# Graph attention on one core: order of the weights' spread, the lane maxima and the one-hots

**Profiler page.** How to read it: one execution, slowest core, us unless ns; L and a number is a source line. 1 busy time by engine, 2 the same in 40 slices (tenths; PEclk the granted TensorE clock), 3 DMA queues, 4 the chain that set the end, 5 groups by cost and what they waited for, 6 DMA issues and landing times. The chain is left out here.

```text
span 3411.3 us, 47940 instructions
## 1 busy us (share of the span) xinstructions
PE 3157.5 (93%) x13945; PEld 2068.9 (61%) x13945; DVE 1344.3 (39%) x3224; ACT 1382.1 (41%) x2450; POOL 878.9 (26%) x935
## 2 busy tenths in 40 slices
PE   5888999969999997699999799999999999999998
PEld 4775555548888885577777555555555555555554
DVE  6991110125666666698999710101100000000012
ACT  4870000224455555677777622222322222222233
POOL 2110000037777760677777300000000000000000
PEclk9999999976777877899999899999999999999999
DMA  2556667623333320666666466666676667766674
GB/s 65 205 206 254 279 281 300 267 63 79 83 81 80 80 67 31 174 181 184 178 178 178 149 262 280 276 286 281 279 288 271 278 281 295 296 271 279 286 297 171
DMA packets 163350, 709.63 MB, mean 208 GB/s; under 512 B 36427, under 2 KB 129482, under 8 KB 150055
## 3 DMA queue, kind: packets, MB, share of 16 engines
q1 hardware_dynamic: 125964, 619.72, 46.3%
q0 software_dynamic: 33920, 84.12, 10.2%
q10 hardware_dynamic: 3224, 2.75, 0.3%
HBM read 658.10 MB, written 48.07 MB: 207 GB/s over the span
## 5 line engine op out<-in xcount | busy, mean ns | idle before, releaser
L1363 PE MATMUL deep_out_psum<-deep_adjacency,deep_scaled_nodes 125*128 125x450 f32 (+1 forms) x1750 | 669.7, 537 | 0.0
L1363 PE MATMUL deep_out_psum<-deep_adjacency,deep_scaled_nodes_odd 125*128 125x450 f32 (+1 forms) x1750 | 669.7, 537 | 0.0
L1601 POOL DMA_INDIRECT source_rows<-gat_source_rows,pair_src x416 | 412.2, 991 | 578.6 <-POOLq L62 452.1
L1363 PEld LDWEIGHTS deep_out_psum<-deep_adjacency,deep_scaled_nodes_odd 125*128 125x128 f32 x1750 | 328.7, 189 | 311.7 <-issue 311.7
L1363 PEld LDWEIGHTS deep_out_psum<-deep_adjacency,deep_scaled_nodes 125*128 125x128 f32 x1750 | 328.4, 189 | 310.4 <-issue 310.4
L2169 POOL DMA_INDIRECT near_room<-gate_source_rows,pair_src x416 | 412.5, 992 | 230.7 <-issue 126.5
L2214 PE MATMUL gate_core_psum<-edge_weights,edge_features_t 128*128 128x256 f32 x832 | 259.3, 393 | 48.1 <-ACT edge_features_t L2248 47.3
L1421 ACT ACTIVATE deep_squares<-deep_aggregate,deep_vectors 128x450 f32<-128x450 f32 (+1 forms) x70 | 46.7, 668 | 618.1 <-DVE deep_aggregate L1488 618.1
L1363 PE MATMUL gcn_out_psum<-adjacency_columns,gcn_scaled_nodes 125*128 125x450 f32 (+1 forms) x700 | 268.2, 538 | 0.0
L1499 DVE SCALAR_TENSOR_TENSOR deep_normed<-deep_aggregate,deep_vectors,deep_squares 128x450 f32<-128x450 f32 (+1 forms) x70 | 47.9, 684 | 531.7 <-ACT deep_squares L1429 531.7
L2216 PE MATMUL gate_core_psum<-gate_target_rows,gate_node_onehot_t 125*128 x1248 | 205.8, 273 | 0.0
(11 more groups left out here) (404 smaller groups left out, 4574.8 us busy)
## 6 DMA issues: line engine op xcount, KB each, us to landing
deep_adjacency<-adjacency SPq DMA_DIRECT2D x69, 5625.0 KB, 16.2
adjacency_columns<-adjacency SPq DMA_DIRECT2D x19, 5625.0 KB, 16.2
adjacency<-adjacency_columns SPq DMA_DIRECT2D x7, 5625.0 KB, 17.5
edge_features<-in_edge_attr_dram SPq DMA_DIRECT2D x416, 64.0 KB
att_node_rows<-pair_dst_rows SPq DMA_DIRECT2D x104, 125.0 KB
gate_node_rows<-pair_dst_rows SPq DMA_DIRECT2D x104, 125.0 KB
source_rows<-gat_source_rows,pair_src POOLq DMA_INDIRECT x416, 2.8
near_room<-gate_source_rows,pair_src POOLq DMA_INDIRECT x416
```

Of the source, the lines that this page charges most:

```text
L1363: m = nc.tensor.matmul(op[:, n % 2, 0:cols], h[l % 2][:, s, :], ring[0:T, n % 2, s, 0:cols], start=s == 0, stop=s == NS - 1)
L1601: pool.indirect_dma_start(xj[:, b % HOLD, q, :], None, d["h_r"], bass.IndirectOffsetOnAxis(ap=c["pair_src"][:, b * PQ + q:b * PQ + q + 1], ...
```

**Timings so far.**

| quantity | value |
|---|---|
| median of three runs | 3410.39 us (3409.29 to 3413.52) |
| profiled execution | 3413.03 us, span 3411.3 us, mean granted TensorE clock 0.933 |
| TensorE busy over the span | 3157.5 us (93%) |
| VectorE, ScalarE, GpSimd busy | 1344.3, 1382.1, 878.9 us |
| attention's gathers issued | from 730.9 to 1268.6 us |
| attention's last merge begins | 1313.7 us |
| window 1000 to 1050 us | TensorE 46.40, VectorE 32.49, ScalarE 26.78, GpSimd 38.12 us busy; clock 0.76 |
| window 1290 to 1300 us | TensorE 8.18, VectorE 5.71, ScalarE 7.74, GpSimd 0 us busy; clock 0.50 |

**Task.**

```python
h_l = (features @ weight_l).reshape(num_nodes, HEADS, OUT_F)
h_r = (features @ weight_r).reshape(num_nodes, HEADS, OUT_F)
x_i = h_l[tgt]
x_j = h_r[src]
e = jnp.sum(jax.nn.leaky_relu(x_i + x_j, NEG_SLOPE) * att, axis=-1)
seg_max = jax.ops.segment_max(e, tgt, num_segments=num_nodes)
exp_e = jnp.exp(e - seg_max[tgt])
seg_sum = jax.ops.segment_sum(exp_e, tgt, num_segments=num_nodes)
alpha = exp_e / jnp.clip(seg_sum[tgt], 1e-16)
messages = x_j * alpha[..., None]
out = jax.ops.segment_sum(messages, tgt, num_segments=num_nodes)
```

**Modification.** On TensorE the spread of the weights (`weights`) is called ahead of the turn of the scores and of the sums by one-hot instead of behind them. On VectorE the lane maxima of a superblock are called ahead of the merge of the same index. On ScalarE the one-hots of block i-8, not i-10, are made at the end of index i. No operation, shape or buffer changes.

```diff
--- before.py
+++ after.py
@@ -1587,7 +1587,7 @@
             s, r = divmod(i - PER_SB - 1 - t, PER_SB)
             return s if r == 0 and 0 <= s < NSB else None
 
-        LATE = NPB + 2 - BEHIND
+        LATE, AHEAD = NPB + 2 - BEHIND, 2
 
         def sums(b):
             return p_z if b >= LATE and (b - LATE) % 2 == 0 else p_a
@@ -1699,12 +1699,12 @@
                     turn_sides(at(i, 3))
                 if 2 <= i <= NPB + 1:
                     scores(i - 2)
+                if at(i, 4) is not None:
+                    weights(at(i, 4))
                 if at(i, 1) is not None:
                     turn_scores(at(i, 1))
                 if i > BEHIND:
                     scatter(i - BEHIND - 1)
-                if at(i, 4) is not None:
-                    weights(at(i, 4))
                 if i < NPB:
                     terms(i)
 
@@ -1779,8 +1779,8 @@
                     copy_ends(at(i, 2))
                 if at(i, 3) is not None:
                     share(at(i, 3))
-                if i >= BEHIND:
-                    onehots(i - BEHIND)
+                if 0 <= i - BEHIND + AHEAD < NPB:
+                    onehots(i - BEHIND + AHEAD)
 
         @block.vector
         def _(dve):
@@ -1896,10 +1896,10 @@
                     onehots_t(i + 1)
                 if at(i, 4) is not None:
                     carried(at(i, 4))
+                if at(i, 1) is not None:
+                    lane_maxima(at(i, 1))
                 if i > BEHIND:
                     merge(i - BEHIND - 1)
-                if at(i, 1) is not None:
-                    lane_maxima(at(i, 1))
 
 
 class Bridge:
```

**Effect.** The kernel needs nearly the same time, 0.22% less.

| | kernel before | changed kernel |
|---|---|---|
| median, runs made together | 3413.36 us (3408.43 to 3416.08, 16 runs) | 3405.27 us (3402.75 to 3411.09, 16 runs) |
| ratio to before | | 0.9978, 95% interval 0.9971 to 0.9985 |
| profiled execution, span | 3411.3 us | 3401.6 us |
| busy time of attention's 416 gathers | 412.2 us | 403.3 us |
| first and last gather begin | 730.9, 1268.6 us | 731.1, 1260.0 us |

The changed kernel is about 7.5 us faster (0.22% of 3413; 5 to 10 us by the interval). The two profiled executions differ by 9.7 us, and 9.4 us of it stand at the end of the attention's last merge; the stages behind it keep that lead.

The account below looks back on a forecast made before the run. GpSimd's gathers were taken to pace the attention, so only the drain could shrink: about 1.7 us from the spread, 1 us from lane maxima, 0 to 0.5 from one-hots, about 3 us in sum, giving 3407 us, range 3400 to 3413.

Parts of the forecast that it names:

- the drain: Attention's work behind the last gather: the only place the change can shorten the stage, about 3 us off, 0.1%.
- Bound: Attention: paced by GpSimd's 416 gathers, one every 1.30 us, with TensorE on their heels.
- The step that failed: Attention while gathers still run: waits the change removes only turn into waits for gathers, worth nothing.
- A gain over 0.2%: Whole kernel: would need twice the named waits to come off the drain; chance 0.15.
- the earlier spread of the weights: Drain, TensorE: with the spread first, VectorE's carried scale and merge issue run under the sum; about 1.7 us off.
- the earlier lane maxima: Drain, turn of the ends: its 2.22 us wait goes, but merge issue follows; about 1 us left on VectorE's chain.
- the one-hots: ScalarE, made two blocks early: same work, nearly never release anything; 0 to 0.5 us.
- the last superblock's spread: Drain: may hold back a sum while waiting for its exponents, which VectorE's own chain should hide.
- The way to the other side: Attention: TensorE's clock falls at another moment, TensorE ends two blocks of 5.2 us behind the gathers; about 3417.5 us.
- The rival: TensorE's loop, from the experiments: with half the gathers, the new order is 5 to 9 us faster; no chance given.

**Why the prediction was right in its range and wrong in where the time came from.**

The prediction was 3407 us (range 3400 to 3413), 3 us or 0.1% less than before, all of it in the drain, the work left after the last gather. Measured were 3405.27 us, inside the range, and a gain of about 7.5 us: over twice the forecast, and just over the 0.2% that was given a chance of 0.15. That 3407 lies so near the measured time is in part luck: it was reckoned from three runs with a median of 3410.39 us, and the sixteen runs beside the changed kernel had 3413.36.

**Main cause.** In the profiled pair the attention's gathers on GpSimd took 403.3 us instead of 412.2, and the last one began 8.6 us earlier with the same start. Score terms followed 1.3 us further behind, and the drain gave 2.1 us: 8.6 - 1.3 + 2.1 is the 9.4 us by which the last merge ended earlier. The gathers got shorter because fewer of them began under a VectorE instruction with two inputs in SBUF (74 before, 52 after, counting message products, second lane scans and segment maxima): their time over the ordinary 0.944 us fell from 18.4 to 9.4 us. The gaps between them stayed at 126.5 us in all, so neither buffers nor TensorE set their pace. That such an instruction holds a gather is shown by an edit: with the message product reading its weights from PSUM the 12.0 us that gathers lost under it became none, and the gathers' busy time fell to 395.4 us. With the lane maxima put back behind the merge and the rest of the change kept, the gathers' gain was gone: they took 413.5 us, and the ratio to before was 0.9997.

Shorter gathers were needed, and not enough. From 800 to 1255 us TensorE got 3117 matmuls done at a granted clock of 0.76, where the kernel before got 3054 at 0.73. At its old pace (455 us for 3054, so 0.149 us each) those 63 matmuls are 9.4 us by an estimate, and it would have trailed the earlier gathers. So it did with the lane maxima alone moved: gathers of 402.3 us, 3080 matmuls at 0.75, last terms 13.8 us behind the last gather, and hardly any time off. Whether the new order or chance gave TensorE the higher clock is not shown.

The Trainium skill, "SBUF — State Buffer", section "Who interferes with whom", says that a VectorE instruction with two SBUF inputs contends with a GpSimd instruction that reads SBUF, and one with a single SBUF input outside its two-port modes does not. This case's trace agrees: 55 gathers under the two-input product lost 12.0 us, 87 under instructions with an input in PSUM lost none. The 15 under the one-hots, whose one input in SBUF is bfloat16, lost 1.1 us; no run here shows why.

**Bound: right, with TensorE close behind as the prediction said.** The gathers were named as what paces the attention, and with half of them left out the kernel of before took 3395.1 us, 18.7 less than the 3413.8 beside it. But TensorE was 95% busy from 800 to 1255 us and waited for gathers only 2.0 us there, so the two limits lie almost on each other.

**The step that failed: waits that the change removes while gathers still run are "worth nothing".** It took the gathers' 1.30 us each as fixed. In its place the stream of gathers itself became 8.6 us shorter. The ordinary gather took 0.944 us and 0.30 us between two, so 1.30 us held about 0.05 us of something else per gather, 20 us in the stage, and a maximum of 1.72 us stood in the row that the prediction quoted. A gain over 0.2% was also said to need twice the forecast waits off the drain; it came with 2.1 us off it. What the change moved on VectorE, the lane scans, moved those holds.

**The drain: right in kind, smaller in size.** There 1.7 us were forecast from the earlier spread of the weights and 1 us from the earlier lane maxima, 3 us with the one-hots. VectorE's wait of 2.18 us for the carried scale (which the spread's matmuls release) and TensorE's wait of 2.22 us before the turn of the lane ends are gone, as forecast, but the drain became only 2.1 us shorter. From the start of the last terms to the turn of the ends it took 15.7 us before and 12.4 after, a little more than the forecast gain; from there to the end of the last merge it took 24.8 and 26.0 us, so 1.2 us were given back. In that part the last superblock's spread now stands 2.52 us ahead of a sum and waits for VectorE, which the prediction took as hidden by VectorE's own chain; that this wait is all of the 1.2 us is not shown.

**The way to the other side: real, though not taken.** TensorE falling behind the gathers was named as the danger, by a clock that falls at another moment. With the lane maxima alone moved, it began its last terms 13.8 us after the last gather, and of 10 us less gather time the kernel showed 1.9 us (ratio 0.9993, interval to 1.0002). Its clock was no lower than before, 0.75 against 0.73; the gathers had run ahead of it. In the changed kernel the last terms began 6.2 us after the last gather.

**The rival.** That the new order takes waits out of TensorE's own loop and so makes it faster did not hold: with half the gathers left out the order of after took 3398.7 us, that of before 3395.1 us, at clocks of 0.76 and 0.78 in the two profiles.

**What stays open.** The pair of scan and message product, broken up by the order of the lane maxima, is systematic: 4.4, 5.0 and 2.4 us in the three profiles of full gathers with the lane maxima behind the merge and the product in SBUF, at most 0.2 us in the four with them ahead. The other part, under the message product alone, is not settled: 12.0 and 12.8 us with the old place, 6.8 and 6.6 us with the new, but 8.9 against 8.5 and 9.2 us once the score terms were lightened, so it may hang on how the two loops happen to lie. Nor is it settled why the whole change kept its gather gain while the lane maxima alone mostly lost it to TensorE. With the score terms lightened, so that TensorE could not interfere, the whole change was worth 5.1 us and the lane maxima alone 1.4 us by their ratios (6.1 and 3.3 us by the medians); in its profiled pair the whole change made the gathers 2 us and the drain 2.3 us shorter.

**What to carry to other kernels.**

A stream of small gathers that "never waits" is not yet a fixed pace: compare its mean with its minimum, and look at what another engine does when the long ones begin. Moving other work between two instructions that read only SBUF (here a merge, with over 1 us of issue and an input in PSUM) can shorten the hold, and reading one input from PSUM removes it. Before counting that gain, look for the next limit: here TensorE's own pace lay a few microseconds behind the gathers, and taking 17 us off the gathers brought nothing.

**What the runs showed of the hardware that was not expected.**

A gather that a message product holds ends 0.81 to 0.83 us after the product ends, whatever its own start (43 gathers before, 30 after, of those that began under a product and took over 0.96 us): in the changed kernel one that began at 973.06 us took 1.22 us against a product that ended at 973.46. The one shown above, which began at 963.08 us under the scan and took 1.70 us, fits this too. One at rest takes 0.94 us. A TensorE that is 93 to 95% busy was granted a mean clock between 0.73 and 0.78 of full speed over the same stretch in different executions, that is, it changed between its two levels, 1.2 and 2.4 GHz; when the gathers don't hold it back, the kernel's times go with that: with the message product from PSUM from 3404.8 to 3423.7 us in twelve runs, at a mean clock over the span of 0.938 in the fastest and 0.928 in the slowest.
